# A convolution, attention and feed-forward block: loads reordered, attention in pairs, feed-forward normalised two chunks ahead

## What was changed

Mix: the load of the image rows (with the two rows of group scales) and the load of the gate scales are separated and signal separate semaphores; in SyncE's order the image rows of a chunk are now asked for between the y loads of the chunk before, and no longer wait for the gates of the chunk before. Attention: the spread matmuls are issued for two blocks at a time, each as soon as VectorE has read that pair of banks; the residual tiles have four buffers, of which the first four of an image are loaded while its projections run; the aggregation of the statistics is gone, and the raw statistics are stored in place of means and variances. Feed-forward: means and variances are formed from the raw statistics at its start; the pair-spreading matmul is replaced by a transpose, and VectorE reads each column twice when it adds; chunks are normalised two ahead rather than one, and loads and stores are interleaved.

```diff
 # mix: SyncE
                 def load_x(s, u, first=False):
                     g = s * 2 + u
                     if not first:
-                        sp.wait_ge(gate_ready, s * 8 + (u - 1) * TILES)
                         sp.wait_ge(resid_part, s * 2 + (u - 1))
                     sp.dma_start(x_in[u][:], d["x_tiles"][g]).then_inc(x_loaded[u], 16)
                     sp.dma_start(gn[u][:].rearrange("p a c -> p (a c)"), d["gn_rows"][g].to_broadcast([TILE, 2 * CH])
                                  ).then_inc(x_loaded[u], 16)
-                    sp.dma_start(inv_in[u][:], d["inv_cols"][s][:, u * TILES:(u + 1) * TILES]).then_inc(x_loaded[u], 16)
+
+                def load_inv(s, u, first=False):
+                    if not first:
+                        sp.wait_ge(gate_ready, s * 8 + (u - 1) * TILES)
+                    sp.dma_start(inv_in[u][:], d["inv_cols"][s][:, u * TILES:(u + 1) * TILES]).then_inc(inv_loaded[u], 16)
...
-                with sp.Fori(1, PAIRS) as s:
-                    for u in range(2):
-                        load_x(s, u)
-                        for t in range(TILES):
-                            load_y(s, u, t)
+                load_x(1, 0)
+                with sp.Fori(1, PAIRS - 1) as s:
+                    load_y(s, 0, 0)
+                    load_y(s, 0, 1)
+                    load_inv(s, 0)
+                    load_y(s, 0, 2)
+                    load_x(s, 1)
+                    load_y(s, 0, 3)
+                    load_y(s, 1, 0)
+                    load_y(s, 1, 1)
+                    load_inv(s, 1)
+                    load_y(s, 1, 2)
+                    load_x(s + 1, 0)
+                    load_y(s, 1, 3)
...
 # attention: SyncE
+                    def load_t1(j):
+
+                        if j >= HELD:
+                            sp.wait_ge(measured, b * CHUNKS + j - HELD + 1)
+                        sp.wait_ge(t2_stored[j % HELD], (b * PER_SLOT[j % HELD] + j // HELD) * 16)
+                        sp.dma_start(t1[j % HELD][:], d["t1_tiles"][b * CHUNKS + j]).then_inc(t1_loaded[j % HELD], 16)
+
                     for i in range(2, 2 * CHUNKS):
                         load(b, i)
+                        if 4 <= i < 4 + HELD:
+                            load_t1(i - 4)
...
 # attention: TensorE
                     wait_link(pe, b, "inv_low")
-                    for j in range(CHUNKS):
-                        pe.wait_ge(sum_ready, b * QT + j * BLOCKS)
-                        spread_rows(wide_ps, j, range(BLOCKS)).then_inc(spread_mm, 1)
-                        for tile_chunk, t in tiles_between[j * 10 // CHUNKS:(j + 1) * 10 // CHUNKS]:
+                    for piece in range(PIECES):
+                        j, pair = divmod(piece, 2)
+                        blocks = range(2 * pair, 2 * pair + 2)
+                        pe.wait_ge(sum_ready, b * QT + max((j - 1) * BLOCKS + 2 * pair + 2, 0))
+                        spread_rows(wide_ps, j, blocks).then_inc(spread_mm, 1)
+                        for tile_chunk, t in tiles_between[piece * 10 // PIECES:(piece + 1) * 10 // PIECES]:
...
 # attention: VectorE
-                        dve.wait_ge(spread_mm, b * CHUNKS + j + 1)
+                        dve.wait_ge(spread_mm, b * 2 * CHUNKS + 2 * j + x // 2 + 1)
...
-                    def aggregate(j):
-                        dve.wait_ge(moments_stored, b * 16)
-                        dve.wait_ge(measured, b * CHUNKS + j + 1)
-                        dve.sem_inc(seen, 1)
-                        for n in range(j * TILES, (j + 1) * TILES):
-                            last = nc.vector.bn_aggr(moments[:, n, :], stats[:, n, :])
-                        last.then_inc(aggregated, 1)
...
 # feed-forward: TensorE
-                    for pair in range(TILES // 2):
-                        pe.wait_ge(out_ready, 2 * g)
-                        for t in (2 * pair, 2 * pair + 1):
-                            last = nc.tensor.matmul(up_ps[pair][:TILE, (t % 2) * CH:(t % 2 + 1) * CH],
-                                                    change[:, t * TILE:(t + 1) * TILE], pair_up[:], start=True, stop=True)
-                        last.then_inc(up_mm, 1)
+                    pe.wait_ge(out_ready, 2 * g)
+                    for t in range(TILES):
+                        last = nc.tensor.transpose(up_ps[u][:TILE, t * 128:(t + 1) * 128], change[:, t * TILE:(t + 1) * TILE],
+                                                   ident[:])
+                    last.then_inc(up_mm, 1)
...
 # feed-forward: VectorE, ahead of the chunks
+                nc.vector.tensor_tensor(mean2[:], even[:, :, 1], odd[:, :, 1], ALU.add).then_inc(halves_ready, 1)
+                nc.vector.tensor_tensor(diff[:], even[:, :, 1], odd[:, :, 1], ALU.subtract).then_inc(halves_ready, 1)
+                nc.vector.tensor_tensor(spread2[:], even[:, :, 2], odd[:, :, 2], ALU.add).then_inc(halves_ready, 1)
...
 # feed-forward: VectorE, chunk by chunk
-                        nc.vector.tensor_tensor(out[u][:, 2 * pair:2 * pair + 2, :],
-                                                up_ps[pair][:TILE, :].rearrange("p (t c) -> p t c", t=2),
-                                                base[u][:, 2 * pair:2 * pair + 2, :], ALU.add).then_inc(out_ready, 1)
-
-                all_steps(dve, normalise, step)
+                        nc.vector.scalar_tensor_tensor(
+                            out=out[u][:, 2 * pair:2 * pair + 2, :].rearrange("p t (c r) -> p (t c) r", r=2),
+                            in0=up_ps[u][:TILE, pair * CH:(pair + 1) * CH].unsqueeze(2).to_broadcast(each), scalar=0.5,
+                            in1=base[u][:, 2 * pair:2 * pair + 2, :].rearrange("p t (c r) -> p (t c) r", r=2),
+                            op0=ALU.mult, op1=ALU.add).then_inc(out_ready, 1)
+
+                normalise(0, 0)
+                normalise(0, 1)
+                with dve.Fori(0, PAIRS - 1) as s:
+                    for u in range(2):
+                        step((s, u), (s + 1, u))
```

More of the change, by code:

```diff
@@ L1182, in mix_phase @@
              "nt1_ready"))
-        x_loaded, t1_stored, nt_stored = ([T.sem(f"{n}{u}") for u in range(2)] for n in ("x_loaded", "t1_stored", "nt_stored"))
+        x_loaded, inv_loaded, t1_stored, nt_stored = ([T.sem(f"{n}{u}") for u in range(2)] for n in (
+            "x_loaded", "inv_loaded", "t1_stored", "nt_stored"))
         y_loaded = [[T.sem(f"y_loaded{u}{t}") for t in range(TILES)] for u in range(2)]
@@ L1255, in _ @@
                     load_x(0, u, first=True)
+                    load_inv(0, u, first=True)
                     for t in range(TILES):
                         load_y(0, u, t, first=True)
-                with sp.Fori(1, PAIRS) as s:
-                    for u in range(2):
-                        load_x(s, u)
-                        for t in range(TILES):
-                            load_y(s, u, t)
+                load_x(1, 0)
[12 more added lines that the diff above has]
+                    load_y(s, 1, 3)
+                last = PAIRS - 1
+                load_y(last, 0, 0)
+                load_y(last, 0, 1)
+                load_inv(last, 0)
+                load_y(last, 0, 2)
+                load_x(last, 1)
+                load_y(last, 0, 3)
+                load_y(last, 1, 0)
+                load_y(last, 1, 1)
+                load_inv(last, 1)
+                load_y(last, 1, 2)
+                load_y(last, 1, 3)
             @block.gpsimd
@@ L1273, in normalise @@
                     g = s * 2 + u
-                    pool.wait_ge(x_loaded[u], s * 48 + 48)
+                    pool.wait_ge(x_loaded[u], s * 32 + 32)
                     if not first:
@@ L1532, in scale_gate @@
                     if t == 0:
-                        dve.wait_ge(x_loaded[u], s * 48 + 48)
+                        dve.wait_ge(inv_loaded[u], s * 16 + 16)
                     dve.wait_ge(u_mm, n + 1)
@@ L1686, in attention_phase @@
         scratch = T.sb("scratch", [128, CHUNK])
-        t1 = [T.sb(f"t1{i}", [TILE, TILES, CH]) for i in range(2)]
+        HELD = 4
+        t1 = [T.sb(f"t1{i}", [TILE, TILES, CH]) for i in range(HELD)]
         stats = T.sb("stats", [TILE, NT, 6])
-        moments = T.sb("moments", [TILE, NT, 2])
         bank = [T.ps(f"bank{i}", [128, 512]) for i in range(8)]
@@ L1697, in attention_phase @@
          alloc_ready, source_ready, turn_mm, turned, z_mm, v_scaled, kv_mm, kv_out_mm, kv_out_ready, fb_mm, upd_ready, proj_mm,
-         t1_biased, t2_ready, measured, aggregated, seen, moments_stored) = (T.sem(n) for n in (
+         t1_biased, t2_ready, measured, stats_stored) = (T.sem(n) for n in (
              "consts_in", "cleared", "raw_in", "split_consts", "high_ready", "low_ready", "qt_mm", "qt_ready", "kt_mm", "k_v_ready", "const_mm", "flow_mm", "spread_mm",
              "sum_ready", "kept_mm", "link", "alloc_ready", "source_ready", "turn_mm", "turned", "z_mm", "v_scaled", "kv_mm",
```

(100 more changed lines are left out.)

14 lines of the change are left out of this document (5 added, 9 removed).

## What the kernel has to compute

```python
x = x + _L0_conv_ref(_gn(x), ...)
t = _to_tokens(x)
t = t + _L1_attn_ref(_ln_t(t), W_qkv, W_proj, b_proj)
t = t + _L1_ffn_ref(_ln_t(t), fc1_w, fc1_b, fc2_w, fc2_b)

# _L0_conv_ref, its end: u is the gate, y the convolved values, shortcut the group-normalised image
out = u * y
return out @ W_o.T + b_o + shortcut

# _L1_attn_ref, its sums over tokens
sink_incoming = 1.0 / (((q + EPS) * (k_sum + EPS)[:, :, None, :]).sum(-1) + EPS)
source_outgoing = 1.0 / (((k + EPS) * (q_sum + EPS)[:, :, None, :]).sum(-1) + EPS)
conserved_sink = ((q + EPS) * ((k * source_outgoing[..., None]).sum(2) + EPS)[:, :, None, :]).sum(-1) + EPS
conserved_source = ((k + EPS) * ((q * sink_incoming[..., None]).sum(2) + EPS)[:, :, None, :]).sum(-1) + EPS
kv = jnp.einsum('bhnd,bhne->bhde', k, v * source_competition[..., None])
x_update = jnp.einsum('bhnd,bhde->bhne', q, kv) * sink_incoming[..., None] * sink_allocation[..., None]
return out @ W_proj.T + b_proj

# _L1_ffn_ref
ll, lh, hl, hh = _haar_dwt2(x)
ll_up = _interp_linear_last(ll, c)
h = jax.nn.gelu(jnp.einsum('bfc,hc->bfh', ll_up, fc1_w) + fc1_b, approximate=False)
ll_new = jnp.einsum('bfh,oh->bfo', h, fc2_w) + fc2_b
return _haar_idwt2(ll_new, lh, hl, hh)
```

## Baseline

| | |
|---|---|
| median of 3 runs | 6130.19 us (6128.32 to 6142.56) |
| profiled execution, its own time | 6134.02 us |
| its span in the trace | 6132.2 us |
| granted TensorE clock, mean | 0.952 of full speed |
| busy, TensorE matmul | 5612.9 us (92%) |
| busy, VectorE | 3901.1 us (64%) |
| busy, ScalarE | 2663.5 us (43%) |
| busy, GpSimd | 2514.1 us (41%) |

### Its profile

How to read it: one execution, slowest core, us unless ns; L and a number is a source line. 1 busy time by engine, 2 the same in 40 slices (tenths; PEclk the granted TensorE clock), 3 DMA queues, 4 the chain that set the end, 5 groups by cost and what they waited for, 6 DMA issues and landing times. The chain is left out here.

```text
span 6132.2 us, 95223 instructions
## 1 busy us (share of the span) xinstructions
PE 5612.9 (92%) x28468; PEld 3885.3 (63%) x28468; DVE 3901.1 (64%) x6384; ACT 2663.5 (43%) x4975; POOL 2514.1 (41%) x1385
## 2 busy tenths in 40 slices
PE   7999869998999999999979999999788888887999
PEld 5666645554555555555556666666566666666998
DVE  4445556665999999999945555555455555554444
ACT  4454237775343333434334444444433333332444
POOL 0000024442999999999844444444011111112332
PEclk9999879999999999999989999999899999998999
DMA  1111567776444444444455555555222222222333
GB/s 40 40 44 36 124 165 229 225 229 191 149 148 150 151 149 148 151 150 149 132 155 153 153 157 157 157 157 157 79 88 84 88 88 84 81 87 89 102 101 93
DMA packets 357603, 783.93 MB, mean 128 GB/s; under 512 B 46015, under 2 KB 148339, under 8 KB 347946
## 3 DMA queue, kind: packets, MB, share of 16 engines
q1 hardware_dynamic: 342144, 730.77, 40.7%
q10 hardware_dynamic: 15344, 51.50, 2.3%
HBM read 447.74 MB, written 334.40 MB: 128 GB/s over the span
## 5 line engine op out<-in xcount | busy, mean ns | idle before, releaser
L674 POOL TENSOR_TENSOR co_prod<-co_cross 111x512 f32<-111x512 f32 x448 | 849.7, 1897 | 0.0
L608 ACT ACTIVATE co_y_out<-co_y_ps 112x512 f32<-112x512 f32 x448 | 268.0, 598 | 927.1 <-PE co_y_ps L554 922.3
L671 POOL TENSOR_TENSOR co_prod<-co_direct 111x512 f32<-111x512 f32 x448 | 577.0, 1288 | 204.3 <-PE co_y_ps L554 115.2
L648 DVE TENSOR_TENSOR co_direct<-co_v_ps,co_spec 111x1024 f32<-111x1024 f32 x448 | 543.8, 1214 | 91.7 <-PE co_v_ps L136 87.5
L1792 POOL TENSOR_TENSOR at_t<-at_t,at_p_bias 112x1024 f32<-112x1024 f32 x56 | 131.5, 2355 | 1106.2 <-DMA at_t<-t_tiles 1106.2
L650 DVE TENSOR_TENSOR co_cross<-co_v_ps,co_spec 111x1024 f32<-111x1024 f32 x448 | 542.0, 1210 | 0.0
L136 PE MATMUL co_v_ps<-co_v_high,co_col_fwd_high 112*111 112x512 f32 x896 | 506.1, 565 | 1.5 <-DVE co_cross L650 1.4
L552 PE MATMUL co_y_ps<-co_prod,co_col_inv 111*112 111x512 f32 x896 | 458.2, 592 | 0.0
L554 PE MATMUL co_y_ps<-co_prod,co_col_inv 111*112 111x512 f32 x896 | 457.5, 592 | 0.1
L1278 POOL TENSOR_TENSOR mx_gx<-mx_x_in,mx_gn 112x1024 f32<-112x1024 f32 x56 | 134.3, 2398 | 687.6 <-DMA mx_inv_in<-inv_cols 687.6
L628 DVE TENSOR_TENSOR co_v_low<-co_v_in,co_v_high 112x1024 fp32r<-112x1024 f32 x224 | 372.7, 1664 | 0.2
(11 more groups left out here) (267 smaller groups left out, 15068.5 us busy)
## 6 DMA issues: line engine op xcount, KB each, us to landing
v_rows<-pr_rows_out SPq DMA_DIRECT2D x56, 1792.0 KB
co_v_in<-v_rows SPq DMA_DIRECT2D x448, 224.0 KB
y_rows<-co_y_out SPq DMA_DIRECT2D x448, 224.0 KB
mx_y_in<-y_rows SPq DMA_DIRECT2D x224, 448.0 KB, 5.2
at_n_raw<-n_t SPq DMA_DIRECT2D x112, 448.0 KB, 3.3
kern_rows<-kr_rows_out SPq DMA_DIRECT2D x28, 896.0 KB
st_x_in<-x SPq DMA_DIRECT2D x56, 448.0 KB, 11.5
pr_x_in<-x SPq DMA_DIRECT2D x112, 224.0 KB
```

The costliest lines, as they stand in the source:

```text
L608: nc.scalar.activation(y_out[:, b, :], y_ps[b % 2][:2 * SIDE, :], ACT.Copy).then_inc(y_ready, 1)
L648: nc.vector.tensor_tensor(direct[b % 2][:], v_ps[b % 2][:POINTS, :], spec[i][:, :2 * WIDE], ALU.mult).then_inc(real_terms, 1)
L671: nc.gpsimd.tensor_tensor(prod[b % 2][:, :WIDE], direct[b % 2][:, :WIDE], direct[b % 2][:, WIDE:], ALU.subtract).then_inc(real_ready, 1)
L674: nc.gpsimd.tensor_tensor(prod[b % 2][:, WIDE:], cross[b % 2][:, :WIDE], cross[b % 2][:, WIDE:], ALU.add).then_inc(combined, 1)
```

## Measured

Run time went down by 5.3%.

The kernel after takes 5814.05 us (median of 4 runs, 5813.27 to 5817.98) against 6135.48 us for the kernel before (median of 4 runs): a ratio of 0.9474, with a 95% interval of 0.9459 to 0.9489.

What follows compares the result with a forecast made beforehand. TensorE was taken to set the pace in the three changed stages, so its idle time and departing work count. Terms 115 + 45 + 25 + 60 + 15 - 5 = 255 us off 6130 gave 5875 us, range 5835 to 5940.

Steps and rivals of the forecast that it cites:

- I take back 115 us; the rest comes back as shorter waits elsewhere: Mix: asking for image rows about one chunk earlier removes 115 us of TensorE's 128.6 us wait for the scaled image.
- 45 us for the pairs: Attention: spread matmuls idle 56.4 us for VectorE; with pairs VectorE's 0.63 us per block becomes the limit, 45 us off.
- 25 for the buffers and the missing aggregation: Attention: output matmuls wait 36.5 us; 34 us of aggregations leave VectorE's queue and residuals arrive earlier, 25 us off.
- With pairs the two engines overlap: Attention spread matmuls: TensorE and VectorE work at the same time, leaving VectorE's 0.63 us per block as limit; 45 us.
- The transposes: Feed-forward: eight matmul records, 1.9 us per chunk, become four transposes of about 0.2 us each; 60 us off.
- The wait for the sums: Feed-forward: the 17.5 us in which the low-band matmuls wait for the sums go; 15 us off.
- The strongest rival of the forecast: Mix: image load ahead of the last y load delays y rows 5 us per chunk, 280 us, giving 6155; slower 0.02.

## Looking back

### Why the forecast was too small

The direction and the places were right: each stage became faster by the change that was named for it. The gain was 66 us larger than forecast, and the time 61 us lower (the kernel before itself measured 6135 us, not 6130). By the two traces the mix is 45 us of that and the feed-forward 16 (160.0 against 115, 90.8 against 75).

**Main cause: the mix is 160 us shorter, half of the whole gain, since TensorE no longer waits for late image rows.** With the reordered loads alone the kernel took 5970.36 us, 161 us less than before. GpSimd's scaled image held TensorE once per chunk, 128.6 us in all; after, one wait of 20.0 us is left, at the start. As the prediction said, GpSimd was late because its loads were: they stood behind the gates of the chunk before, for which SyncE waited 269.8 and 242.2 us in the two halves of its loop.

**The step that failed: "I take back 115 us; the rest comes back as shorter waits elsewhere".** It priced the wait by its idle time alone and took some off, and it put the clock at nothing. The term is 160 us: TensorE is idle 107.9 us less in the stage (139.4 to 31.5), which is the wait, and busy 52.1 us less on the same matmuls (1135.25 to 1083.17 us), which the step left out. About a microsecond behind some of the waits the granted clock falls to 0.50 for some 3 us of dense work, and the mean over the mix was 0.96. With matmuls of no use put into the wait, and the loads as late as before, the mean clock rose to 1.00 and the kernel became 32 us faster (ratio 0.9942, 0.9923 to 0.9961, which is 24 to 47 us), the mix 36.9 us by the traces. So some 32 to 37 of the 52 us are the clock. The rest, 15 to 20 us, was not taken apart. One part of it is likely to be the way in which idle time is counted: at one such wait the profile counts 2.15 us, from the modelled end of the last matmul, but that matmul started at 3620.58 us, such matmuls otherwise follow each other in 0.12 us, and the next one started at 3623.01, 2.31 us late. The difference of 0.16 us, for 55 waits, would be 9 us (an estimate from this wait).

**Attention: the sum was right by accident.** Forecast were 45 us for the pairs and 25 for the buffers and the missing aggregation. The pairs alone, put into the kernel before, gave 13 us (ratio 0.9978, 0.9967 to 0.9989), of which the traces show only 2.8 in the attention itself; taken out of the kernel after, they cost 15 us by the medians and 20 by the length of the attention. The step that failed is "With pairs the two engines overlap": the wait did fall by 39.8 us, but four blocks run side by side in four row groups of the array, two take as long as four (0.31 us a pass), and TensorE's busy time on them rose by 38.4 us. The forecast read the wait and not what halving the batch does to the matmuls. The buffers and the missing aggregation gave 43 to 49 us (the attention without the pairs, before against after, and 64 less the 15 of the pairs), nearly twice the forecast: the wait of the output matmuls for VectorE's residual adds fell from 36.5 to 3.4 us, and these matmuls ran faster, 384 ns each in place of 408.

**Feed-forward: right mechanisms, small sizes, and not additive.** The transposes were priced at 60 us; in the kernel after, putting the matmuls back costs 66. The wait for the sums was priced at 15 us of 17.5; but 6.8 of the 17.5 are one stretch that waited for nothing the profile shows and is there after too, so that 10.7 us are the wait. The rest of the stage's gain, 90.8 - 66 = 25 us, is what normalising two ahead and the interleaved loads and stores give without the transposes: with the matmuls put back the stage takes 492.7 us, against 517.8 before. It exceeds the counted wait, since a wait costs more than the idle time shown: in one step 0.41 us was lost where 0.25 was counted, in the step next to it 0.31, which for 56 steps is 17 to 23 us (an estimate). The two parts added up because they came together: the transposes alone gave 34 us, since the shorter step let the wait for the sums grow from 10.7 to 42.1 us. The strongest rival of the forecast, y rows delayed by the image load ahead of them, did not come: TensorE waits for nothing in the middle of the mix, 990.00 us busy of 990:

```profile
3130.00:4120.00 990.00, 990.00 (x6174) 721.86 (x6173) 668.30 (x1389) 551.37 (x926) 491.82 (x206) 1.00 0.59 178
```

### What to carry to other kernels

Price a recurring wait of TensorE by its idle time and by the granted clock behind it: what the mean clock of the stage lacks to 1.00 is a part of what removing the wait gives back, here 32 to 37 us beside 108. The idle time counted can itself be less than the wait costs, here 0.25 us for 0.41 in the feed-forward. Before a batch of small matmuls is split to start sooner, look whether its members ran side by side in the array: half the batch can take the whole time. A shorter step helps by its full price only when the next-longest chain of that step is moved out of the way too.

### What the runs showed of the hardware

In the feed-forward after, VectorE's normalisation meets GpSimd's addition, which it did not before. In the timeline of the kernel after the first of its four instructions takes 2.37 us, where one took 0.41 before, and ends just behind GpSimd's:

```profile
5603.83 2.35 POOL L2269 TENSOR_TENSOR ff_base<-ff_t,ff_n 112x1024 f32<-112x1024 f32 x1 [5.04 <-DVE ff_out L2430]
...
5603.96 2.37 DVE L2404 TENSOR_SCALAR ff_n<-ff_t,ff_norm 112x256 f32<-112x256 f32 x1 [0.21 <-DVE ff_norm L2399]
```

The whole group went from a mean of 410 to 918 ns, which cost nothing here, since TensorE is the limit (395.00 us busy of 395 from 5395 to 5790 us). The Trainium skill ("SBUF — State Buffer", section "Terms", the entry on the shared port pair) says that VectorE and GpSimd take that pair for a whole instruction and that the loser waits; the end of VectorE's instruction, 0.15 us behind GpSimd's, agrees.
